# Matmul order and eviction order in the output stage of an attention and gated-FFN layer on eight cores

### What is the reference?

```python
xn = _layernorm(x, axis=-1)
x = x + _L0_attn_ref(xn, Wq, Wkv, Wo) + _L0_ffn_ref(xn, A_w, B_w, Wq_w, keys)
# attention: q = xn @ Wq (32 heads of 128), one shared k and v (xn @ Wkv), ALiBi bias, causal softmax
#   return out @ Wo                                    # out: 2048 x 4096, Wo: 4096 x 4096
# FFN: z = xn @ A_w.T, scaled per expert by the gate of the 16 best of 64
#   out = einsum('bsn,on->bso', z_gated, B_w) * 2.0    # z_gated: 2048 x 512
```

### What does the change do?

In the first three quarters the two loops are exchanged: block `k8` is now outer and tile `t` inner, so successive matmuls go to different banks. In the last quarter the 64 matmuls with `Wo` of all eight tiles come first, in the same order; then the tiles are taken in pairs, the four `zgT` matmuls of the two tiles in turn, and then the two evictions, stores and loads of x of the pair. The number of matmuls, their shapes, the buffers and the waits ahead of a stretch are as before.

```diff
                 if quarter < 3:
-                    for t in range(NT):
-                        for k8 in range(8):
-                            k = quarter * 8 + k8
+                    for k8 in range(8):
+                        k = quarter * 8 + k8
+                        for t in range(NT):
                             pe_q = p.op("tensor", lambda E, b=fbanks[t][2], kk=k,
...
-                for t in range(NT):
-                    sl = t % 3
-                    for k8 in range(8):
+                for k8 in range(8):
+                    for t in range(NT):
                         p.op("tensor", lambda E, b=fbanks[t][2], kk=24 + k8,
                              k8_=k8, ss=sl2, tt=t: E.matmul(
                             b[:], QC[:, kk, tt * 128:(tt + 1) * 128],
                             wo_slab[ss][:, k8_, :], start=False, stop=False))
-                    pe_f = None
+                for t0p in range(0, NT, 2):
+                    pe_fp = {}
                     for n in range(4):
-                        pe_f = p.op("tensor", lambda E, b=fbanks[t][2], nn=n, pp=par,
...
+                        for t in (t0p, t0p + 1):
+                            pe_fp[t] = p.op("tensor", lambda E, b=fbanks[t][2], nn=n,
...
+                    for t in (t0p, t0p + 1):
+                        sl = t % 3
+                        pe_fin_last = pe_fp[t]
+                        p.wait("vector", "pe", pe_fp[t])
+                        p.wait("vector", "dsr%d" % sl, xrd_ds[t])
+                        p.need("vector", ("ost", t % 2))
+                        dv_o = p.op("vector", lambda E, b=fbanks[t][2], ss=sl,
...
+                        p.release(fbanks[t][:2], "dv", dv_o)
...
+                        p.release(("ost", t % 2), "do%d" % (t % 2), do_v)
+                        if t + 3 < NT:
+                            issue_xrd(t + 3)
```

More of the change, by code:

```diff
@@ L866, in build_program @@
                             wo_slab[ss][:, k8_, :], start=False, stop=False))
-                    pe_f = None
+                for t0p in range(0, NT, 2):
+                    pe_fp = {}
                     for n in range(4):
-                        pe_f = p.op("tensor", lambda E, b=fbanks[t][2], nn=n, pp=par,
[L870 to L890, removed]
+                        for t in (t0p, t0p + 1):
+                            pe_fp[t] = p.op("tensor", lambda E, b=fbanks[t][2], nn=n,
+                                            pp=par, tt=t: E.matmul(
+                                b[:], zgT[:, nn, tt * 128:(tt + 1) * 128],
+                                b_view[pp][:, nn, :],
+                                start=False, stop=(nn == 3)),
+                                inc="pe" if n == 3 else None)
@@ new lines, in build_program @@
+                    for t in (t0p, t0p + 1):
[5 more added lines that the diff above has]
+                        dv_o = p.op("vector", lambda E, b=fbanks[t][2], ss=sl,
+                                    so=t % 2: E.tensor_add(
+                            v_ost[so], b[:], v_xrd[ss]), inc="dv")
+                        p.release(fbanks[t][:2], "dv", dv_o)
+                        p.release(("xrd", sl), "dv", dv_o)
+                        p.wait("scalar", "dv", dv_o)
+                        do_v = p.op("scalar", lambda E, r=tok0 + t * 128, so=t % 2,
+                                    ff=fsp: E.dma_start(
+                            out=dout[r:r + 128, ff * 512:(ff + 1) * 512], in_=v_ost[so]),
+                            inc="do%d" % (t % 2), incby=16)
+                        p.release(("ost", t % 2), "do%d" % (t % 2), do_v)
+                        if t + 3 < NT:
+                            issue_xrd(t + 3)
```

### What does the profiler show before the change?

How to read it: one execution, slowest core, us unless ns; L and a number is a source line. 1 busy time by engine, 2 the same in 40 slices (tenths; PEclk the granted TensorE clock), 3 DMA queues, 4 the chain that set the end, 5 groups by cost and what they waited for, 6 DMA issues and landing times.

```text
span 5326.6 us, 42735 instructions; the slowest of 8 cores (5263.1 to 5326.6 us)
## 1 busy us (share of the span) xinstructions
PE 3640.9 (68%) x15108; PEld 1492.5 (28%) x15108; DVE 1289.1 (24%) x2247; ACT 1187.6 (22%) x1884; POOL 167.4 (3%) x175
## 2 busy tenths in 40 slices
PE   1576666666565589993476656566677677779999
PEld 1332222221111134442232223233222121124443
DVE  4211122114444400003301122223333323320000
ACT  4102232222222200003102333334433333310000
POOL 0000000000000000000000000000000000000000
PEclk9887777777777799996688777777788888889888
DMA  4353231221011056664252221211110110036654
GB/s 120 58 70 57 49 55 35 49 49 18 5 16 16 0 113 134 130 130 134 64 79 49 41 49 33 42 32 33 22 16 0 16 13 3 0 62 128 124 121 104
DMA packets 288491, 302.10 MB, mean 57 GB/s; under 512 B 28192, under 2 KB 249376, under 8 KB 282400
## 3 DMA queue, kind: packets, MB, share of 16 engines
q0 software_dynamic: 244800, 165.26, 22.7%
q1 hardware_dynamic: 25056, 100.54, 5.8%
q10 hardware_dynamic: 18432, 33.56, 1.7%
HBM read 429.53 MB, written 33.55 MB: 87 GB/s over the span
## 4 chain that ended last, share of the span: by engine, by line
PE 57%; DVE 14%; DMA 12%; ACT 10%; issue 6%; DVEq 0%; ACTq 0%; POOL 0%; SPq 0%; POOLq 0%
PE ps_a L438 20%; DMA wstream<-wq 4%; DVE scratch L610 4%; PE ps_c L559 4%; PE ps_a L853 4%; ACT astream L758 4%; PE ps_t L564 4%; PE ps_s L577 3%; PE ps_t L853 3%; PE ps_s L853 3%; PE ps_c L853 3%; DMA out<-scratch 3%; DMA scratch<-x 3%; PE ps_c L702 3%; ACT astream L596 2%
## 5 line engine op out<-in xcount | busy, mean ns | idle before, releaser
L438 PE MATMUL ps_a<-xnT,wstream 128*128 128x512 bf16 x4096 | 1108.8, 438 | 98.9 <-DMA wstream<-wq 98.7
L596 ACT ACTIVATE astream<-ps_s,scratch 128x512 bf16<-128x512 f32 x628 | 425.6, 689 | 1051.8 <-PE ps_s L577 776.3
L438 PEld LDWEIGHTS ps_a<-xnT,wstream 128*128 128x128 bf16 x4096 | 450.3, 111 | 733.4 <-issue 391.6
L702 PE MATMUL ps_c<-scratch,vT 128*128 128x256 bf16 x735 | 208.3, 383 | 498.3 <-DVE scratch L677 197.1
L758 ACT ACTIVATE astream<-scratch,cols 128x128 bf16<-128x128 f32 (+10 forms) x240 | 207.5, 865 | 1219.0 <-DVE scratch L748 1217.3
L559 PE MATMUL ps_c<-astream,vT 128*128 128x512 bf16 x680 | 285.5, 420 | 197.5 <-ACT astream L596 187.4
L449 DVE TENSOR_SCALAR QC<-ps_a 128x512 bf16<-128x512 f32 x128 | 88.5, 692 | 1263.0 <-PE ps_a L438 1086.7
L587 DVE TENSOR_TENSOR ps_s<-ps_s,scratch 128x512 f32<-128x512 f32 x252 | 174.4, 698 | 512.8 <-PE ps_s L577 506.2
L564 PE MATMUL ps_t<-astream,onescol 128*1 128x512 bf16 x680 | 279.5, 411 | 0.0
L618 PE MATMUL ps_t<-scratch,onesr 1*128 1x512 bf16 x68 | 39.4, 579 | 333.1 <-DVE scratch L614 333.1
L577 PE MATMUL ps_s<-QC,kT 128*128 128x512 bf16 x628 | 263.8, 440 | 0.0
(11 more groups left out here) (108 smaller groups left out, 3118.7 us busy)
## 6 DMA issues: line engine op xcount, KB each, us to landing
wstream<-wq POOLq DMA_DIRECT2D x64, 1024.0 KB, 14.2
astream<-wo POOLq DMA_DIRECT2D x64, 1024.0 KB, 10.3
scratch<-x SPq DMA_DIRECT2D x16, 2048.0 KB, 8.8
scratch<-x SPq DMA_DIRECT2D x128, 256.0 KB, 5.7
out<-scratch ACTq DMA_DIRECT2D x128, 256.0 KB, 5.2
scratch<-ab SPq DMA_DIRECT2D x30, 1088.0 KB, 5.1
astream<-awt POOLq DMA_DIRECT2D x16, 1024.0 KB, 11.5
wstream<-bwt POOLq DMA_DIRECT2D x16, 512.0 KB, 10.8
```

Source lines behind the costliest of these rows:

```text
L438: E.matmul(ps_a[b][:], wq_half_view[hh][:, kk % 16, mm * 128:(mm + 1) * 128], xnT[:, kk, t2 * 512:(t2 + 1) * 512], start=(kk == 0), stop=( ...
L596: ii=idx: E.activation(astream[:, ss * 1024:ss * 1024 + 512], b[:, 0:512], AF.Exp, bias=v_bc[:, hh, ii:ii + 1]), inc="ac")
L702: E.matmul(ps_c[b][:, 0:256], vT[:, jj * 128:(jj + 1) * 128], u[:, c0:c0 + 256], start=st, stop=fin), inc="pe")
```

### How fast was the old version?

| | |
|---|---|
| time of the kernel, median of 2 runs | 5320.33 us (5282.95 to 5357.7) |
| profiled execution, its time | 5328.14 us |
| its span, slowest core | 5326.6 us (all cores 5263.1 to 5326.6) |
| TensorE matmul busy | 3640.9 us, 68% of the span |
| VectorE busy | 1289.1 us, 24% |
| ScalarE busy | 1187.6 us, 22% |
| mean granted TensorE clock of that core | 0.805 of full speed |
| chain that ended last | TensorE 57%, VectorE 14%, DMA 12%, ScalarE 10% |

### What happened to the run time?

Slower: a run takes 3.3% more time than it did.

The kernel after the change took 5557.9 us (median of 11 runs, 5473.86 to 5787.92) against 5362.72 us for the kernel before (10 runs, 5282.95 to 5516.64). The ratio is 1.0328, 95% interval 1.0256 to 1.0401: slower.

A forecast was written before the change was run, and what follows sets the result against it. The prediction took TensorE to set the output stage's pace, 94 to 99% busy. Idle adding some 10.5 us a stretch, 168 us in 16 stretches, with two clock terms roughly cancelling, led to 5485 us, range 5400 to 5550.

The forecast's parts named there:

- The exchanged loops gain nothing: Output stage, first three quarters: full-speed matmuls show no cost of staying in one bank, so no gain from exchanging loops.
- The loss is in the last quarter: End of a stretch: what moves is the eviction, with the first pair ready only when 24 matmuls are left.
- Two output slots set the pace of the evictions: Stretch's end: a pair needs the stores of the pair before, taken as 6 us a pair.
- 13 us of idle a stretch against 1 to 3 before, 10.5 us more, 168 us in 16 stretches: TensorE between stretches: evictions of 19.4 us less 6.4 us under matmuls leave this idle, the forecast's main loss.
- three cycles of 6 us and two evictions: Eviction train at a stretch's end: with evictions of 0.69 us, 19.4 us from first start to last end.
- The cover of 24 matmuls: Matmuls left in the stretch when the first pair is ready, said to hide 6.4 us of the evictions.
- The idle before: TensorE between stretches, kernel before: 1 to 3 us, with 1.19 us read from the trace.
- The sum, 5485 us: Whole kernel: predicted time, range 5400 to 5550; chance of slower by over 2% 0.79.
- The clock terms: Output stage: low clock after idle against lifting the last 300 us's 0.81, up to 0.05 us a matmul; roughly cancelling.
- The opposite term: Last 300 us: idle may lift the granted clock of 0.81, worth up to 0.05 us a matmul.
- The other way: Output stage: 4 us stores lose 80 us, full clock in last four stretches regains 55; 5345 us; within 2%: 0.17.

### Why was the prediction right?

The main cause is that the change moved the evictions of a stretch to its end, where hardly any matmul covers them. Eight tiles leave through two output slots, which a store frees only when it has landed, so the eight evictions take some 21.5 us in either matmul order (21.51 us in a stretch before, 21.55 after). Before, 17.9 us of that ran beside matmuls; after, 5.15 us. TensorE, which starts the next stretch only when all eight banks are read, idled 4.1 us a stretch before and 16.45 after, mean of eight cores. On cores 0 to 3, which show no stretch at a granted clock of 0.81 in this stage in either profiled execution, the 14 waits between stretches grew by 172 us a core, the end of the first half's stage by 11 us and the end of the kernel by 10 us: 193 of the 198 us by which their spans grew.

Point by point:

- *The exchanged loops gain nothing.* Right. With the loops of the first three quarters exchanged alone, the ratio was 0.9957 (0.9926 to 0.9988), and a matmul began every 0.216 us, as before at full clock. The Trainium skill, page "TensorE: Matmul & The Clock Gate", section "Wait — 56ns, not 53.3ns?", gives 215.7 ns between starts at 512 columns and the 2.4 GHz clock; this trace agrees. So no time was to be gained there.
- *The loss is in the last quarter.* Right: with the last quarter's order alone the ratio was 1.0394 (1.0329 to 1.0459) and the idle 16.2 us a stretch.
- *Two output slots set the pace of the evictions* (the loads of x were named, but no wait was put down to them). Right as to which ends last: with eight x slots in place of three the loss stayed (ratio 1.0355, idle 16.8 us). But the x slots lie close behind. With eight output slots in place of two the idle fell only to 11.5 us, because the evictions then waited for x; only with eight of both did it fall to 1.55 us, and the lowest time to 5253.56 us, under the 5282.95 us of the kernel before, with the matmul order of the change.
- *13 us of idle a stretch against 1 to 3 before, 10.5 us more, 168 us in 16 stretches.* Right in kind, with the terms too small: 12.35 us more a stretch, and 198 us on cores 0 to 3. The train was taken as 19.4 us, three cycles of 6 us and two evictions; it measured 21.55, since one of the three cycles in the stretch that was looked at took 9.2 us (5148.50 to 5157.66). The load of the next slab of `Wo` ran beside that cycle: it was issued at 5147.91 and took 12.5 us, and the two stores of the cycle took 8.3 and 9.1 us, where the stretch's other six took 2.4 to 6.1. The cover of 24 matmuls was taken as 6.4 us, at the pace of a granted clock of 0.81; at full clock it was 5.15 us. The idle before was read from a stretch at 0.81 too, where the same matmuls cover more (1.19 us of idle); at full clock it was 3.87 us, and 4.1 on average. The last error took back part of the other two. That all 16 stretches pay, also the two that end a half, was right.
- *The sum, 5485 us.* It is nearer than its terms, and that is luck. It was added to 5320.33 us, the median of two executions of which one took 5357.7; from the lowest time before, 5282.95 us, the forecast 168 us lead to 5451 us, and 5473.86 was measured, 191 us more. And the profiled execution after, 5485.44 us, is compared with one before whose two slowest cores ran at the lower clock.
- *The clock terms roughly cancel.* They don't: one is small, the other large where it occurs. After an idle of 16.64 us the first ten or so matmuls come every 0.43 us, the 1.2 GHz level, and then every 0.216: about 10 x 0.21 = 2.1 us. But after an idle of 3.87 us the kernel before paid nearly as much: its first 16 matmuls took 5.14 us where 16 x 0.216 = 3.46 us were due, 1.7 us. By these two stretches the restart costs some 0.4 us a stretch more; counted over both output stages of cores 1 to 5, 147 matmuls a core began 0.43 us after the one before them where 100 did, an estimated 47 x 0.21 = 10 us. The opposite term was seen in the profiled execution before: its cores 6 and 7 were granted 0.81 in the last 300 us of the stage and took 5319.0 and 5326.6 us, where cores 0 to 3 took 5263.1 to 5283.3; after, such a stretch of clock didn't occur in the profile. In the two output stages together, cores 6 and 7 lost 148 and 154 us by the change and the other six 193 to 218, so the clock gave back an estimated 50 us there. What that is worth over many executions wasn't separated.
- *The other way, 5345 us by stores of 4 us and a clock restored for 55 us.* Its second half came on cores 6 and 7, as just said; its first didn't: the median landing of a store fell only from 5.2 to 4.8 us, and the train stayed as long as it was.

The order itself is harmless, then: what it costs is the difference between a train that the buffers set and the matmuls that are left to cover it. A kernel with a cover in between shows the rule: with four of the last quarter's eight blocks of `Wo` done ahead for all tiles, 56 matmuls were left behind the first finished tile, and a stretch with a train of 23.41 us and 11.85 us of cover idled 11.81 us. The Trainium skill, page "Perfetto Trace Analysis", section "Optimization Strategy", says that the same gap repeating on the engine that should be saturated can mean too little SBUF or PSUM for the next tile. Here that is what it meant: a core showed seven such gaps in each half, and more SBUF slots cut each to 1.55 us.

### What carries over to other kernels?

When work that finishes several accumulators is reordered, look at what drains them: the time from the first accumulator's finish to the last one's release, less the engine work still left behind that first finish, is the idle to expect. Take the drain's length from a trace of the kernel before, where it may lie hidden beside the matmuls, at the clock at which the stage usually runs. And if a drain is held by slots, count all of its slots: freeing the stores alone handed the wait to the loads.

### What did the runs show that was not expected?

- The train of evictions already ran at the pace of its stores in the kernel before, nearly hidden: 21.5 us of train beside 18 us of matmuls. Hence also the kernel before left 4.1 us a stretch, and the kernel with eight slots of both kinds went below it in its best execution (5253.56 against 5282.95 us; without an interval, this isn't shown as a gain).
- The landing time of the same 256 KB moves with the schedule around it: in 300 us of the second half's stage on core 4 a store landed in 4.5 us (median) in the kernel after, in 6.1 with eight output slots, and in 7.4 with eight slots of both kinds; x loads in 4.5, 5.8 and 6.9 us. The traces point to the loads of weights: in the kernel after, the stores that had a load of a `Wo` slab or of `B` beside them for more than half of their time landed in 7.2 us (median of all cores), those that had one for less than a tenth in 4.6; in the kernel before it was 7.7 and 4.7. No run moved these loads, so that they are the cause isn't shown.
- With the idle gone, a wait for the next slab of `Wo` shows: 2.3 us a stretch on average in the first half on core 0 ((38.0 - 22.0) / 7, from its waits).
